# A graph layer's slot table: indirect stores to slot and block instead of one-hot products

**Profile.** One profiled execution on the slowest core, in us unless ns is written; L12 is line 12 of the kernel. 1 busy time (PEld: TensorE's weight loads), 2 busy tenths in 40 slices (PEclk: granted clock), 3 DMA queues, 4 the chain that ended last, 5 costly groups with the idle time before them and its releaser, 6 DMA issues.

```text
span 2345.8 us, 47200 instructions
## 1 busy us (share of the span) xinstructions
PE 2251.9 (96%) x10032; PEld 1602.9 (68%) x10032; DVE 2050.6 (87%) x6521; ACT 1500.1 (64%) x2961; POOL 1445.6 (62%) x1479
## 2 busy tenths in 40 slices
PE   5999999999999996999999999999999999999995
PEld 3888888888888885666666666666666666666663
DVE  5888888888888885799999999999999999999998
ACT  2545545445455453577777777777777777777776
POOL 4444444444444432577777777777777777777774
PEclk9999999999999998999999999999999999999998
DMA  4766766676667665566667666666666766666663
GB/s 137 243 243 245 249 244 243 245 249 244 243 245 249 243 235 211 198 228 227 224 222 228 228 231 219 225 218 225 218 222 224 224 219 223 226 222 225 219 220 112
DMA packets 200157, 527.51 MB, mean 225 GB/s; under 512 B 52392, under 2 KB 61248, under 8 KB 200128
## 3 DMA queue, kind: packets, MB, share of 16 engines
q1 hardware_dynamic: 124024, 320.32, 39.0%
q0 software_dynamic: 75264, 206.47, 27.2%
q10 hardware_dynamic: 840, 0.40, 0.1%
HBM read 475.16 MB, written 206.78 MB: 291 GB/s over the span
## 4 chain that ended last, share of the span: by engine, by line
PE 38%; DVE 25%; POOL 16%; issue 16%; DVEq 2%; DMA 1%; POOLq 1%; ACT 0%; SPq 0%; ACTq 0%
PE banks L980 35%; POOL rs L446 6%; POOL mg L373 5%; PE banks L996 4%; DVE zd L911 3%; DVE xn L917 3%; DVE st L958 3%; POOL rs L454 3%; DVE rhn L894 3%; DVE diff L906 3%; DVE tg L922 2%; POOL xb L439 2%; DVE oh L885 2%; DVE ag L964 2%; DVE uu L933 2%
## 5 line engine op out<-in xcount | busy, mean ns | idle before, releaser
L980 PE MATMUL banks<-whh,xts 128*128 128x512 f32 (+1 forms) x3136 | 1089.6, 486 | 0.0
L980 PEld LDWEIGHTS banks<-whh,xts 128*128 128x128 f32 x3136 | 552.2, 190 | 312.6 <-issue 281.9
L373 POOL DMA_INDIRECT mg<-messages,rows_now x392 | 468.2, 1194 | 171.5 <-issue 80.2
L373 POOL DMA_INDIRECT xsrc<-in_x,src_now x196 | 186.8, 953 | 390.9 <-PE banks L996 385.4
L439 POOL TENSOR_TENSOR xb<-xs,betab 128x512 f32<-128x512 f32 x196 | 250.5, 1278 | 198.3 <-DVE ag L964 198.3
L980 PE MATMUL banks<-mg,oh 128*128 128x512 f32 (+1 forms) x1568 | 323.3, 348 | 36.4 <-DVE npre L900 17.9
L508 ACT ACTIVATE msg<-banks 128x512 fp32r<-128x512 f32 (+1 forms) x392 | 192.3, 491 | 248.5 <-PE banks L980 220.0
L571 ACT ACTIVATE banks<-banks,rcount 128x768 f32<-128x768 f32 x392 | 326.4, 871 | 33.0 <-PE banks L980 23.3
L980 PEld LDWEIGHTS banks<-mg,oh 128*128 128x128 f32 x1568 | 253.8, 189 | 127.0 <-issue 75.1
L583 ACT ACTIVATE yy<-uu,nmr,rs 128x256 f32<-128x256 f32 x392 | 214.0, 593 | 168.9 <-DVE nmr L953 168.8
L685 DVE TENSOR_TENSOR msg<-banks,msg 128x512 fp32r<-128x512 f32 (+1 forms) x392 | 199.9, 551 | 100.3 <-ACT msg L508 100.3
(11 more groups left out here) (134 smaller groups left out, 4142.4 us busy)
## 6 DMA issues: line engine op xcount, KB each, us to landing
messages<-msg SPq DMA_DIRECT2D x196, 772.0 KB, 3.3
xts<-in_xt SPq DMA_DIRECT2D x196, 256.0 KB, 6.6
xs<-in_x SPq DMA_DIRECT2D x196, 256.0 KB, 3.5
out_y<-yy SPq DMA_DIRECT2D x196, 256.0 KB, 3.6
near<-tile_blocks SPq DMA_DIRECT2D x49, 128.0 KB, 4.4
mg<-messages,rows_now POOLq DMA_INDIRECT x392, 7.7
xsrc<-in_x,src_now POOLq DMA_INDIRECT x196, 3.9
xdst<-in_x,dst_now POOLq DMA_INDIRECT x196, 3.0
```

The source lines that it names most:

```text
L373: nc.gpsimd.indirect_dma_start(out=dst_tile, out_offset=None, in_=rows, in_offset=bass.IndirectOffsetOnAxis(ap=table, axis=0), bounds_chec ...
L980: return nc.tensor.matmul(out_, lhsT, rhs, start=start, stop=stop, skip_group_check=skip)
```

**Starting point.**

| what | us |
|---|---|
| median of 3 runs | 2348.32 (2346.98 to 2348.96) |
| the profiled execution's own time | 2347.51 |
| its span | 2345.8 |
| busy: PE | 2251.9 (96%) |
| busy: VectorE | 2050.6 (87%) |
| busy: ScalarE | 1500.1 (64%) |
| busy: GpSimd | 1445.6 (62%) |
| 400 to 600 us (edge stage): PE, VectorE, GpSimd busy | 200.00, 163.86, 93.31 |
| 900 to 950 us (passage to the node stage): PE, VectorE, GpSimd busy | 26.75, 20.12, 19.04 |
| 1100 to 2300 us (node stage): PE, VectorE, GpSimd busy | 1180.91, 1134.78, 896.40 |

**Reference program.**

```python
h = concatenate([x[row], x[col]], axis=-1)            # row = src, col = dst
msgs = silu(h @ W1.T + b1) @ W2.T + b2
agg = segment_sum(msgs, row, n_nodes) / (cnt + 1e-8)  # cnt: edges of the node
gi = agg @ w_ih.T + b_ih;  gh = x @ w_hh.T + b_hh
r, z = sigmoid(i_r + h_r), sigmoid(i_z + h_z)
n = tanh(i_n + r * h_n)
x_new = (1.0 - z) * n + z * x
out = layernorm(x + gamma * (x_new - mu) / sqrt(var + 1e-5) + beta)
```

**Change tried.** The product of `oha` and `ohb` is gone, and with it the decoding in the bank. VectorE writes instead, per tile, the flat address rank * 392 + block (`place_now`); GpSimd stores the 128 row numbers of the tile (4 bytes each) to these addresses of a DRAM table by an indirect DMA, eight tiles behind the gathers, and copies four tiles' row numbers at a time (`rows_to_place`). The table in DRAM is filled first with `EMPTY`; after the last tile GpSimd reads it back into `slot_row`, and VectorE compares it once.

```diff
+            sp.wait_ge(st_empty, 2)
+            sp.dma_start(slot_table.rearrange("(s b) a -> s (b a)", b=BLOCKS), slot_row[:, :]).then_inc(st_put, 16)
...
+            nc.gpsimd.memset(slot_row[:, :], int(EMPTY)).then_inc(st_empty, 1)
...
+            def rows_to_place(t0, earlier, side):
+                for u in range(XE):
+                    need(pool, placed[side * XE + u], 16 * earlier)
+                nc.gpsimd.tensor_copy(row_now[:, side * XE:side * XE + XE], row_of[:, bass.ds(t0, XE)]).then_inc(idx_now, 1)
+
+            def place_rows(t, at):
+
+                need_apart(pool, pool_passed, e_place, t + 1)
+                nc.gpsimd.indirect_dma_start(
+                    out=slot_table, out_offset=bass.IndirectOffsetOnAxis(ap=place_now[:, at:at + 1], axis=0),
+                    in_=row_now[:, at:at + 1], in_offset=None,
+                    bounds_check=last_place, oob_is_err=False).then_inc(placed[at], 16)
...
                     gather(xsrc[:, u, :], src_now[:, side, u:u + 1], x, got_src[u])
                     gather(xdst[:, u, :], dst_now[:, side, u:u + 1], x, got_dst[u])
+                    if u == XE - 1:
+                        then()
+                    if place:
+                        place_rows(t0 + (u - 2 * XE), side * XE + u)
...
+            for at in range(2 * XE):
+                pool.wait_ge(placed[at], 16 * len(range(at, TILES, 2 * XE)))
+            nc.gpsimd.dma_start(slot_row[:, :], slot_table.rearrange("(s b) a -> s (b a)", b=BLOCKS)).then_inc(st_got, 16)
...
+                need(dve, placed[u], g * 16)
                 dve.wait_ge(e_slot, t + 1)
-                nc.vector.tensor_scalar(oha[:, u % 2, :], slots[:, :], ranks[:, bass.ds(t, 1)],
-                                        cst[:, bass.ds(C_CODE + t, 1)], ALU.is_equal, ALU.mult).then_inc(e_one, 1)
+                nc.vector.scalar_tensor_tensor(out=place_now[:, u:u + 1], in0=ranks[:, bass.ds(t, 1)], scalar=float(BLOCKS),
+                                               in1=blkf[:, bass.ds(t, 1)], op0=ALU.mult, op1=ALU.add).then_inc(e_place, 1)
...
-                if n == TILES + 2:
-                    table_fields(t_step)
                 if n == TILES + 3:
-                    table_rows(t_step, 0, tab_ready)
+                    dve.wait_ge(st_got, 16)
+                    nc.vector.tensor_scalar(slot_used[:, :], slot_row[:, :], float(EDGES_PAD), None, ALU.is_lt)\
+                        .then_inc(tab_ready, 1)
...
-                pe.wait_ge(e_one, 2 * t + 2)
-                mm(p_cnt[:, 0:BLOCKS], ohl[:, u % 2, :], ohb[:, u % 2, :], first, True, True)
-                mm(p_tab[:, 0:BLOCKS], oha[:, u % 2, :], ohb[:, u % 2, :], first, True, True).then_inc(e_tab, 1)
+                pe.wait_ge(e_one, t + 1)
+                mm(p_cnt[:, 0:BLOCKS], ohl[:, u % 2, :], ohb[:, u % 2, :], first, True, True).then_inc(e_tab, 1)
```

More of the change, by code:

```diff
@@ L42 @@
 C_PART = C_CODE + TILES
-C_SLOT = C_PART + 1
+C_ROW = C_PART + 1
+C_SLOT = C_ROW + TILES
 C_ALL = C_SLOT + P
@@ L58, in constants @@
     c[:, C_PART] = i + 1
+    c[:, C_ROW:C_ROW + TILES] = i[:, None] + t * P
     c[:, C_SLOT:C_SLOT + P] = np.where(i < SLOTS, i, NEVER)[None, :]
@@ L81, in gnn_layer @@
         tile_blocks = nc.dram_tensor("tile_blocks", [TILES, P], fp16, kind="Internal").ap()
+        slot_table = nc.dram_tensor("slot_table", [P * BLOCKS, 1], i32, kind="Internal").ap()
         counts = nc.dram_tensor("counts", [2, BLOCKS * P], f32, kind="Internal").ap()
@@ L123, in gnn_layer @@
         src_now, dst_now = sb("src_now", [P, 2, XE], i32, until=early), sb("dst_now", [P, 2, XE], i32, until=early)
-        ohb, oha = sb("ohb", [P, 2, BLOCKS], fp16, until=early), sb("oha", [P, 2, P], fp16, until=early)
+        ohb, oha = sb("ohb", [P, 2, BLOCKS], fp16, until=early), sb("oha", [P, 1, P], fp16, until=early)
         ohl = sb("ohl", [P, 2, P], fp16, until=early)
         up_to_tile, later = sb("up_to_tile", [P, 2], until=early), sb("later", [P, 2], until=early)
+        place_now = sb("place_now", [P, 2 * XE], i32, until=early)
+        row_now = sb("row_now", [P, 2 * XE], i32, until=early)
+        row_of = sb("row_of", [P, TILES], i32, until=early)
         near = sb("near", [P, 2, SPAN], fp16, until=early)
@@ L177, in gnn_layer @@
         got_near = sems("got_near", 2)
+        e_place, placed, st_empty, st_put, st_got = sem("e_place"), sems("placed", 2 * XE), sem("st_empty"), sem("st_put"), sem("st_got")
         pool_passed, dve_passed, sp_passed = sem("pool_passed"), sem("dve_passed"), sem("sp_passed")
-        t_step, tab_ready, rc_step, rc_ready = sem("t_step"), sem("tab_ready"), sem("rc_step"), sem("rc_ready")
+        tab_ready, rc_step, rc_ready = sem("tab_ready"), sem("rc_step"), sem("rc_ready")
         node_const, mg_zero = sem("node_const"), sem("mg_zero")
@@ L380, in _, with indices, gather_edges @@
             last_row = pool.to_reg(EDGES_PAD - 1)
+            last_place = pool.to_reg(SLOTS * BLOCKS - 1)
+            nc.gpsimd.memset(slot_row[:, :], int(EMPTY)).then_inc(st_empty, 1)
             pool.wait_ge(ld_e, 32)
-            def gather_edges(t0, turn_no, side):
-                if not isinstance(turn_no, int) or turn_no >= 2:
+            def rows_to_place(t0, earlier, side):
[8 more added lines that the diff above has]
+                    bounds_check=last_place, oob_is_err=False).then_inc(placed[at], 16)
+            def indices(t0, turn_no, side, earlier=None):
+                if earlier is not None:
                     for u in range(XE):
                         pool.wait_ge(got_dst[u], 16 * (turn_no - 1))
+                    rows_to_place(t0 + (-2 * XE), earlier, side)
                 nc.gpsimd.tensor_copy(src_now[:, side, :], srci[:, bass.ds(t0, XE)]).then_inc(idx_now, 1)
                 nc.gpsimd.tensor_copy(dst_now[:, side, :], dsti[:, bass.ds(t0, XE)]).then_inc(idx_now, 1)
-                pool.wait_ge(idx_now, 2 * turn_no + 2)
+            def gather_edges(t0, turn_no, side, then, place=True):
+                pool.wait_ge(idx_now, turn_no * 3 + 1 if place else 2 * turn_no + 2)
                 for u in range(XE):
@@ L393, in gather_edges, with turn, then @@
                     gather(xdst[:, u, :], dst_now[:, side, u:u + 1], x, got_dst[u])
+                    if u == XE - 1:
+                        then()
+                    if place:
+                        place_rows(t0 + (u - 2 * XE), side * XE + u)
             E_TURNS = TILES // XE
-            gather_edges(0, 0, 0)
+            N_PLACED = 3 * E_TURNS
+            def turn(n):
+                def then():
+                    if n + 1 < E_TURNS:
+                        indices((n + 1) * XE, n + 1, (n + 1) % 2, None if n < 1 else (n + 1) // 2 - 1)
+                    else:
+                        rows_to_place((n - 1) * XE, (n + 1) // 2 - 1, (n + 1) % 2)
+                gather_edges(n * XE, n, n % 2, then, place=n >= 2)
+            indices(0, 0, 0)
+            turn(0)
             nc.gpsimd.memset(halves[:, :], -0.5).then_inc(node_const, 1)
-            with pool.Fori(0, E_TURNS // 2) as g:
+            pool.wait_ge(st_put, 16)
+            for n in range(1, 5):
+                turn(n)
+            with pool.Fori(2, E_TURNS // 2 - 1) as g:
                 for side in range(2):
-                    gather_edges((g * 2 + (side + 1)) * XE, g * 2 + (side + 1), (side + 1) % 2)
+                    def then():
+                        indices((g * 2 + (side + 2)) * XE, g * 2 + (side + 2), side, g)
+                    gather_edges((g * 2 + (side + 1)) * XE, g * 2 + (side + 1), (side + 1) % 2, then)
+            for n in range(E_TURNS - 2, E_TURNS):
+                turn(n)
+            for n in range(E_TURNS, E_TURNS + 2):
+                pool.wait_ge(idx_now, N_PLACED + n - E_TURNS - 1)
+                for u in range(XE):
+                    place_rows((n - 2) * XE + u, n % 2 * XE + u)
+                    if n == E_TURNS and u == 0:
+                        rows_to_place((n - 1) * XE, (n + 1) // 2 - 1, (n + 1) % 2)
+            for at in range(2 * XE):
+                pool.wait_ge(placed[at], 16 * len(range(at, TILES, 2 * XE)))
+            nc.gpsimd.dma_start(slot_row[:, :], slot_table.rearrange("(s b) a -> s (b a)", b=BLOCKS)).then_inc(st_got, 16)
             pool.wait_ge(rb_ready, 2)
@@ L419, in copy_rows @@
                         .then_inc(idx_now, 1)
-                    pool.wait_ge(idx_now, 2 * E_TURNS + duo(q, u))
+                    pool.wait_ge(idx_now, N_PLACED + duo(q, u))
                 def gather_rows(q, u):
@@ L614, in _ @@
             nc.vector.memset(ranks[:, :], 0.0).then_inc(idx_ready, 1)
+            nc.vector.tensor_copy(row_of[:, :], cst[:, C_ROW:C_ROW + TILES]).then_inc(st_empty, 1)
             dve.wait_ge(idx_ready, 11)
@@ L1081, in tail @@
                     pe.wait_ge(cn_ready, 2)
-                    pe.wait_ge(tab_ready, 1)
                     for of, bank in ((edges_of, p_cnt), (at_least_1, p_tab)):
```

**After the run.** The kernel now needs 1.4% less time.

The changed kernel took 2314.17 us (median; 2313.05 to 2316.02), the kernel before 2347.65 us (2345.4 to 2348.96) beside it on the same chip. The ratio is 0.986, with a 95% interval of 0.9845 to 0.9875: faster by 33.5 us. The profiled execution took 2313.91 us, its span is 2312.2 us.

What follows compares the result with a forecast made beforehand. The prediction took TensorE to set the edge stage's pace, with GpSimd's turn just under it. Its terms, -32 + 6 - 4 + 2 = -28 us, gave 2320 us, with a range of 2307 to 2350 us.

Steps and rivals of the forecast that it cites:

- TensorE's removed product: Edge stage, TensorE: the product is worth its pitch of 0.16 us, not its 0.33 us duration; 32 us less over 196 tiles.
- the price: Edge stage, GpSimd: third indirect transfer and copying add some 1.4 us per tile, making 4.1 us, under TensorE's 4.27 us.
- the 6 us: Edge stage: allowance of 6 us more for stretches in which GpSimd's added work doesn't fit under TensorE's pace.
- The strongest way to the other side: Edge stage: a 1.6 us store makes GpSimd need 4.7 us per tile; about 2400 us; chance of slower overall 0.13.
- The end of the edge stage: End of edge stage: VectorE's table decoding before its message work, 6.1 us, goes away; counted as 4 us gained.
- The start: Kernel start: filling the table and loading a larger constant lose 2 us.
- that stage would not change: Node stage: claimed to stay as it was, with no term in the sum.

**Why the prediction was right, and where its terms were off.**

**The main cause is TensorE's removed product.** The prediction said that TensorE set the pace of the edge stage and that the product was worth its pitch, 0.16 us, not its duration of 0.33 us, so 32 us over 196 tiles. That held, a little under the sum. The tile went from 4.43 to 4.27 us, the last tile's transposes came 30.3 us earlier, and with a product of that size put back alone, unread, the changed kernel took 2344.62 instead of 2314.17 us: 30.5 of the 33.5 us. By the Trainium skill, TensorE: Matmul & The Clock Gate, Back-to-back issue gap, the gap of an isolated warm product is its columns over 2.4 GHz and 2.5 ns, while in a stream of weight loads and products the same formula over-counts at many columns; for 392 columns the formula gives an estimate of 166 ns. The trace agrees with the formula, though a weight load belongs to each product here: the `oha` product started at 501.96 and the next at 502.12 us, at a granted clock of 1.00.

**GpSimd took the price, and it fitted.** The prediction reckoned 1.4 us more per tile, 4.1 us of GpSimd's time in all, under TensorE's 4.27 us, and allowed 6 us for stretches in which it wouldn't fit. The store took 1.02 us and its turn fitted: from 100 to 800 us TensorE was busy without a break, and no part of the 6 us shows. This term was mis-sized, 6 us against none. The estimate of 4.1 us was near: in the changed kernel GpSimd had 0.24 us per tile of 4.27 us left beyond the 0.3 us before every transfer, so it needed about 4.03 us. With the product of counts cut to 8 columns it followed TensorE down to 4.12 us per tile (2287.28 us), and TensorE had no wait there either. So GpSimd's own limit, the second one of this stage, lies at or below 4.12 us; where, was not measured.

**The strongest way to the other side** was that the store could hold GpSimd for 1.6 us, so that GpSimd would set the pace and the time would rise to 2400 us. The mechanism is there, the condition wasn't: the store held GpSimd for 1.02 us. With a second store per tile GpSimd needed 5.26 us per tile, TensorE waited for the gathers, and the kernel took 2517.01 us.

**The end of the edge stage was worth more than said.** The prediction took 4 us from 6.1 us of decoding, counted from the first operation of its second half. From the last transposes to the last message operation the changed kernel was 7.4 us shorter. The 4 us were right for what they counted: the second half of the decoding set VectorE's message work back by 4.0 us. What failed is that the term stopped there. The first half (five operations of 0.47 us) was not counted; it cost only 0.7 us, since VectorE would have waited for ScalarE meanwhile. And TensorE's part was left out, 2.7 us: before the change its eight transposes of the counts waited 4.12 us for the finished table, and TensorE, left without work meanwhile, came back at a lower clock. It was busy for 1.01 us from 905 to 910 us, and from 910 to 915 us its granted clock was 0.55, close to the lower of its two levels (1.2 of 2.4 GHz); the transposes held the chain for 1.94 us against 0.87 us after the change, and twelve products took 3.81 us, against 2.35 us for twelve such at a clock of 1.00.

With the decoding alone put back, nothing reading it and the transposes free to go ahead of its second half, the stretch grew by 5.5 of the 7.4 us and the kernel by 6.8 us (2320.98 us): 0.5 us behind the first half, 4.2 us behind the second, and 0.7 us behind TensorE's products, whose granted clock fell to 0.66. The 1.9 us that this leaves are as long as the transposes' 1.94 us in the chain before, but the wait for the finished table was not tried alone, so that part is argued.

**The start cost nothing.** Two microseconds were set aside for filling the table and for the longer constant. GpSimd did wait 4.06 us for the fill, at 15 to 19 us, but the first tile after the setup began at 41.49 us instead of 41.56 us: that wait was not on the path.

**Something was missed at the entry of the node stage.** The prediction said that stage would not change. Its 1418 us did so by only 0.7 us, but between the last message operation and the first copy of rows 3.4 us were lost. The chain shows where: behind GpSimd's branch into the node stage stands "issue" of 3.92 us, a time in which GpSimd waits for nothing that the profile shows; before it was 0.49 us. Not the readback of the table: it was issued at 858.14 us and VectorE had used it by 872.6 us, 17 us before that stretch began. The stretch took 3.92 to 5.04 us in all four traces with this GpSimd program: 4.47 us with the product put back, 4.23 us with the counts cut, 5.04 us with the decoding put back. With a second store per tile, which makes that program longer still, the stretch at that place was 0.49 us again, and one of 2.60 us stood behind the first copy, where the changed kernel had 0.63 us. That fits a cost of where the code lies, not of what the store does. By the Trainium skill, Runtime: NRT & Kernel Launch, Instruction fetch mechanics, a taken branch whose target isn't among the two pages held makes the engine fetch it by DMA before it goes on. The traces agree so far: one packet on the instruction queue lies in each of the five long stretches and none in the 0.49 us before the change. No run isolates it, and this part stays argued.

The sum was -32 + 6 - 4 + 2 = -28 us, and -33.5 us came: up to the last tile's transposes -30.3, end of the edge stage -7.4, entry of the node stage +3.4, the rest within 1 us. The result lay in the range; the product was right, and the total was 5.5 us off, mostly for the two terms that didn't come (+6 and +2). That it wasn't further off is in part luck: the 3.4 us that nobody expected at the entry of the node stage and the 3.4 us that the end of the edge stage gave beyond the 4 us cancelled.

**What to carry to other kernels.**

An operation in a pipelined stream of products is worth the pitch to the next start, not its printed duration; put an unread twin of it back to test it. Work may be moved to an engine with idle time as long as its whole turn, the fixed pause before each transfer included, stays under the pace of the engine that leads; reckon that turn before, since here one more transfer per tile turned 2314 into 2517 us. A long run of vector work in the passage between two stages costs more than its own time: here TensorE's transposes waited behind it, and TensorE came back at a lower clock.

**What the runs showed of the hardware.**

The time that an indirect transfer holds GpSimd hardly depends on the bytes: 1.02 us for 128 rows of 4 bytes, 0.96 to 0.98 us for 128 rows of 1 KB, 0.99 us for rows of 6 KB at the entry of the node stage, where VectorE was mostly idle, and about 0.30 us between one and the next. It isn't fixed: over the whole node stage the same gathers of 6 KB rows took 1.19 us on average (0.98 to 1.57 us). By the Trainium skill, Perfetto Trace Analysis, DMA Instruction — SWDGE (GPSIMD), the profile's end of such an instruction is when the last descriptors have been generated, not when the data have landed. The trace agrees: the gathers of `xsrc` held GpSimd for 0.95 us and landed 3.9 us after the issue in the kernel before.

The 128 scattered writes of 4 bytes per tile cost the DMA engines little. In the edge stage their busy share rose from 0.69 to 0.72, and the traffic from 245 to 255 GB/s, but a tile was also 4% shorter: with the product put back, and the tile at 4.42 us again, the stores left the share at 0.70, the traffic at 245 GB/s, and the median landing of a message store over the kernel at 3.3 us, as before the change. The 4.0 us that this landing took in the changed kernel's trace is not explained: with the decoding put back, at the same pace, it was 3.4 us.
